# A selective scan and a mixture of experts in one kernel: gathers issued three experts ahead, a first expert begun on three of five row tiles, weights split inside the last chunk, and a re-ordered prologue

### What is the reference?

```python
def scan_block(x):                       # x: (8, 256, 128), already normalised
    xp = x @ W_xproj.T                   # 64 + 16 + 16 columns
    delta = softplus(xp[..., :64] @ W_dt.T + b_dt)
    B, C = xp[..., 64:80], xp[..., 80:]
    A = -exp(A_log)                      # (128, 16)
    for t in range(256):                 # one state of 128 x 16 per sequence
        h = h * exp(delta[t][:, None] * A) + x[t][:, None] * delta[t][:, None] * B[t]
        y[t] = (h * C[t]).sum(-1)
    return y + x * D

def expert_block(x):                     # 2048 rows, already normalised
    probs = softmax(x @ router.T)        # 8 experts, each row takes its best two
    # an expert keeps at most 640 rows; the shares of the kept ones are scaled anew
    for e in range(8):
        rows = x[rows_of_expert[e]]                      # 640 slots x 128
        h = (rows @ W_pre[e].T) * silu(rows @ W_gate[e].T)   # 640 x 512
        out[rows_of_expert[e]] += (h @ W_post[e].T) * share
```

### Which lines change?

Lines of the kernel after differ a little from those before; names are kept. In parts:

- **Prologue.** `WARM` early 20 to 24, rows 18 to 5, turned 6 to 4, gathered 4 to 8. On ACT the spreading matrix (`sel_r`) is made before the weight product is copied, and `nega` after the first turned rows.
- **First chunk.** Tiles 8 to 15 are normalised on POOL, once the low parts of chunk 0 are written; DVE has none of them left in the chunk. DVE's first recurrence stands before its second `u_step`. `DIRECT` is 3. `stack` keeps two chunks in place of four, with a wait of SP for the spreads of two chunks earlier.
- **Last chunk.** The rounding (ACT) and the low parts (POOL) of the weights of experts 0 and 1 stand between the steps of chunk 3; `win_p` has memory of its own.
- **Routing.** In `rstd2` on POOL the power comes second in place of third, and DVE waits for it alone. ACT loads the table of silu right after its last exponential.
- **Experts.** Buffers of gathered rows, row numbers, shares and results are three (`LEAD`). POOL's program is gathers 0, 1, 2, and then for each e: gathers e+3, scatters e. The waits for scatters reach back to e-3. In expert 0 PE turns three tiles, runs four units, turns the other two, makes table 2 and runs the other four; DVE writes the one-hots of expert 3 in units 4 to 7 (four in each).
- **Loops.** All eight experts are written out on every engine.

```diff
-DIRECT = 2
+DIRECT = 3
-WARM = dict(early=20, rows=18, turned=6, parts=20, rows2=46, slots=30, columns=34, gathered=4)
+WARM = dict(early=24, rows=5, turned=4, parts=20, rows2=46, slots=30, columns=34, gathered=8)
+LEAD = 3
...
-        stack = sb("stack", [P, 2, 2, T], F32R)
+        stack = sb("stack", [P, 2, 2, 2 * CH], F32R)
...
+        win_p = sb("win_p", [P, 2, 2, 2, DFF], F32R)
...
+                if c > 1:
+                    sp.wait_ge(s_dx_spread, NG * (c - 1))
+                    sp.wait_ge(s_delta_spread, NG * (c - 1))
...
-            dve.wait_ge(s_rstd, 7)
-            for j in range(2 * TPC, 3 * TPC):
-                normalise(j)
...
             def chunk(c):
                 for vv in range(UPC):
+                    if c == 0 and vv == 1:
+                        scan_step(0, 0)
                     u_step(c, vv)
-                    if c == 0 and vv == 2:
-                        for j in range(3 * TPC, NT):
-                            normalise(j)
...
-                    if vv or c:
+                    if vv > 1 or c:
...
-            dve.wait_ge(s_rstd2, NC)
+            dve.wait_ge(s_mean2, 3 * NC - 1)
...
-                if above_zero(16 * NQ * (e - 1)):
-                    dve.wait_ge(s_scattered, 16 * NQ * (e - 1))
+                if e >= LEAD:
+                    dve.wait_ge(s_weighed, NQ * (e - LEAD + 1))
+                    dve.wait_ge(s_scattered, 16 * NQ * (e - LEAD + 1))
...
                 for un in range(2 * FC):
+                    if e == 0 and un == FC:
+
+                        tokens_low(0, 0, (1,))
+                        gather_rows(LEAD - 1)
...
                     decay(c, vv)
+                    if c == NC - 1 and vv in (0, 1, 3, 4):
+
+                        e, k = ((0, 0), (0, 1), None, (1, 0), (1, 1))[vv]
+                        act.wait_ge(s_in_weights[e], 32)
+                        a.activation(win_p[:, e, 0, k], win_s[:, e, k], ACT.Copy).then_inc(s_in_high, 1)
...
+            nc.scalar.preload_act_table(ACT.Silu)
...
             pool.wait_ge(s_low, 2)
+            pool.wait_ge(s_xn, 2 * TPC)
+            pool.wait_ge(s_rstd, 7)
+            for j in range(2 * TPC, NT):
+                g.tensor_scalar(xn[:, j, :], xt[:, j, :], mv[:, j, 0:1], rstd[:, j:j + 1], ALU.subtract,
+                                ALU.mult).then_inc(s_xn, 1)
...
                     product(c, vv)
+                    if c == NC - 1 and vv in (1, 2, 4, 5):
+                        e, k = ((0, 0), (0, 1), None, (1, 0), (1, 1))[vv - 1]
+                        pool.wait_ge(s_in_high, 2 * e + k + 1)
+                        g.tensor_tensor(win_p[:, e, 1, k], win_s[:, e, k], win_p[:, e, 0, k].bitcast(F32),
+                                        ALU.subtract).then_inc(s_in_low, 1)
...
+            for e in range(LEAD):
+                gathers(e)
+            for e in range(E):
+                if e + LEAD < E:
+                    gathers(e + LEAD)
+                scatters(e)
...
+                if e == 0:
+                    turn(0, range(QA))
+                    up(0, 0, range(FC))
+                    turn(0, range(QA, NQ))
+                    table(LEAD - 1)
+                    up(0, 0, range(FC, 2 * FC))
+                else:
+                    up(e, b, range(2 * FC))
+                down(e, b, range(0, 2))
+                turn(e + 1)
+                down(e, b, range(2, 4))
+                if e + LEAD < E:
+                    table(e + LEAD)
```

278 lines of the change are left out of this document (116 added, 162 removed).

### Where does the old version spend its time?

The page is one execution under the profiler, slowest core; times in us unless marked ns, Lnnn a source line. Parts: engine busy times, 40 slices in busy tenths (PEclk is TensorE's granted clock), DMA queues, the critical chain, the costliest instruction groups (busy, mean ns, idle before and its releaser), DMA issues.

```text
span 318.8 us, 4724 instructions
## 1 busy us (share of the span) xinstructions
PE 264.2 (83%) x1446; PEld 195.3 (61%) x1446; DVE 229.7 (72%) x559; ACT 125.7 (39%) x270; POOL 211.9 (66%) x166
## 2 busy tenths in 40 slices
PE   7993999999999999987098799949994979895830
PEld 4652554545545444546066799949993969895830
DVE  4598999999999999988885376736772757552300
ACT  2573356537745533513000344325432525352310
POOL 3156977988898766753506505878688888785762
PEclk9999699999999999999679699978998898998895
DMA  7066220061024101102201203353626353432422
GB/s 224 8 153 220 66 66 1 7 158 36 0 66 100 35 0 33 33 0 68 67 0 36 49 2 124 43 141 41 143 35 144 37 147 35 75 40 28 39 26 18
DMA packets 20613, 20.26 MB, mean 64 GB/s; under 512 B 2608, under 2 KB 14704, under 8 KB 20592
## 3 DMA queue, kind: packets, MB, share of 16 engines
q1 hardware_dynamic: 13040, 14.56, 15.9%
q0 software_dynamic: 7040, 5.25, 12.9%
q10 hardware_dynamic: 512, 0.19, 0.3%
HBM read 10.75 MB, written 5.05 MB: 50 GB/s over the span
## 4 chain that ended last, share of the span: by engine, by line
PE 44%; DVE 16%; issue 12%; POOL 11%; DMA 10%; ACT 3%; POOLq 1%; SPq 1%; ACTq 0%; DVEq 0%
PE psum L1342 11%; POOL out L1218 9%; DMA out<-ring,sid 6%; PE psum L1306 6%; PE psum L1507 5%; DVE ring L505 5%; PE psum L1281 4%; PE psum L1528 4%; PE psum L1508 4%; PE psum L1509 4%; DVE ring L514 3%; DMA stack<-parts 2%; DMA wdt_s<-in_wdt 1%; DMA ring<-rows,gid 1%; PE psum L1485 1%
## 5 line engine op out<-in xcount | busy, mean ns | idle before, releaser
L1158 POOL TENSOR_TENSOR ring<-ring,cbc 128x1024 f32<-128x1024 f32 x31 | 73.6, 2375 | 20.2 <-DVE ring L514 14.0
L1218 POOL DMA_INDIRECT out<-ring,sid x40 | 63.6, 1589 | 16.8 <-issue 10.1
L514 DVE TENSOR_TENSOR_SCAN ring<-psum,ring 128x1024 f32<-128x1024 f32 x32 | 72.7, 2275 | 0.0
L1201 POOL DMA_INDIRECT ring<-rows,gid x40 | 38.8, 969 | 38.8 <-issue 22.6
L1342 PE MATMUL psum<-ring,cst 128*128 128x512 f32 x128 | 61.1, 601 | 0.4 <-POOL ring L1158 0.4
L918 ACT ACTIVATE psum<-psum,nega 128x510 f32<-128x510 f32 x64 | 39.5, 657 | 50.1 <-PE psum L1306 49.6
L1507 PE MATMUL psum<-stack 128*128 128x320 f32 x128 | 45.6, 356 | 15.4 <-DVE ring L783 15.3
L1306 PE MATMUL psum<-stack,sel_r 128*128 128x512 f32 x120 | 49.3, 500 | 8.1 <-DVE ring L514 5.7
L1034 ACT ACTIVATE ring<-psum 128x320 f32<-128x320 f32 x64 | 28.0, 438 | 64.4 <-PE psum L1509 64.0
L783 DVE TENSOR_TENSOR ring<-psum,ring 128x320 f32<-128x320 f32 x64 | 31.2, 491 | 21.4 <-ACT ring L1034 20.2
L1508 PE MATMUL psum<-stack 128*128 128x320 f32 x128 | 43.8, 342 | 0.0
(11 more groups left out here) (169 smaller groups left out, 287.8 us busy)
## 6 DMA issues: line engine op xcount, KB each, us to landing
stack<-parts SPq DMA_DIRECT2D x16, 256.0 KB, 3.8
win_s<-in_wg SPq DMA_DIRECT2D x8, 256.0 KB, 3.3
win_s<-in_w SPq DMA_DIRECT2D x8, 256.0 KB, 3.7
w_s<-in_w SPq DMA_DIRECT2D x8, 256.0 KB, 2.8
xt<-in_x SPq DMA_DIRECT2D x4, 256.0 KB, 4.5
out<-xt SPq DMA_DIRECT2D x4, 256.0 KB, 3.3
rows<-xn SPq DMA_DIRECT2D x4, 256.0 KB, 2.3
ring<-rows,gid POOLq DMA_INDIRECT x40, 2.6
```

Source lines behind the costliest of these rows:

```text
L514: v.tensor_tensor_scan(hh[:, s].rearrange("p a b -> p (a b)"), decays(c, vv), uu[:, s].rearrange("p a b -> p (a b)"), 0.0, ALU.mult, ALU.a ...
L1158: g.tensor_tensor(hc[:, s], hh[:, s], cb, ALU.mult).then_inc(s_product, 1)
L1218: g.indirect_dma_start(out=out, out_offset=bass.IndirectOffsetOnAxis(ap=sid[:, b, q:q + 1], axis=0), in_=ye[:, b, q, :], in_offset=None, c ...
```

### What were the times without the change?

| | |
|---|---|
| median of 3 runs | 320.84 us (319.1 to 321.26) |
| the profiled execution's own time | 320.61 us |
| its span, first to last instruction | 318.8 us |
| busy: PE, DVE, POOL, ACT | 264.2, 229.7, 211.9, 125.7 us |

### What was predicted before the run?

Bounds: PE/ACT chain behind zero matmuls (prologue), DVE (scan), DVE's small operations (routing), POOL's transfers (experts). -2.3 - 4.3 + 1.0 - 3.6 - 7.2 = -16.4 from span 318.8 gives 302.4, plus 1.8: 304.2 us, range 297.5 to 311.

### What happened to the run time?

The kernel now needs 5.8% less time.

The changed kernel takes 301.41 us (median of 4 runs, 301.32 to 301.59), the kernel before 321.05 beside it (319.1 to 322.33). The ratio is 0.9425, 95% interval 0.9382 to 0.9468: faster by 5.75%. The forecast was 304.2 with a range of 297.5 to 311. The profiled execution took 301.43 with a span of 299.6 and a mean granted clock of 0.949.

A forecast was written before the change was run, and what follows sets the result against it.

The forecast's parts named there:

- The prologue: Prologue: fewer zero matmuls let PE turn the first rows earlier; -2.3 us, ends -1.2 and -2.9.
- The first chunk: Scan's start: second recurrence starts earlier on DVE and all of it arrives; -4.3 us, from 2.5 to 4.8 gained.
- The normalisations on POOL: First chunk: eight normalisations take POOL 3.2 us, half and twice as ends, hidden in its idle; cost 0, end +1.
- The last chunk: End of scan: POOL's weight work makes the last products later; +1.0 us, ends 0 and 1.8.
- PE's sums and the residual wait for them: Last chunk: the mechanism by which last products about 1.0 us later were to cost that time.
- The routing: Routing: four DVE lines become short with POOL idle there; -3.6 us, ends -2.5 and -3.9.
- The experts: Experts: POOL's transfer list shortens and starts earlier; -7.2 us, 7.9 if the clock holds, 4.9 if not, ends -3 and -9.
- half of the 2.2: Experts: half of POOL's 2.2 us scattered over late row numbers and long single scatters was expected to remain.
- the front's gain is eaten: Rival, scan: PE or POOL is the bound, so the first chunk's 4.3 becomes about 0; 309.3 us, chance 0.10.
- three ahead brings POOL nothing: Rival, experts: extra gathers only move, giving -2 instead of -7.2; 309.4 us, chance 0.11.
- slower: Rival, experts: written-out loops need more instruction loads that stop PE, DVE and POOL; 335.4 us, chance 0.04.
- More than counted: Rival: full clock through prologue and expert 0, no late products; -20.6, 300.0 us, chance 0.07.

The follow-up runs named there:

- Experiment 4: Changed kernel with the old prologue zero-matmul numbers (20, 18, 6): 305.18 us; the same plus eleven zero matmuls in the first chunk's fourth step: 302.62.
- Experiment 3: Changed kernel with its first-chunk part undone: whole 305.65 us; only the eight normalisations back on DVE 305.75; only two direct steps in place of three 302.71.
- experiment 6: Changed kernel with weight splits of experts 0 and 1 moved to chunks 1 and 2: 300.86 us; with gathers of experts 3 to 7 spread: 301.06; both: 300.02.
- Experiment 1: Changed kernel with the first two experts' weights split behind the last products again: 304.31 us.
- experiment 5: Changed kernel with expert 0 turning all five tiles before its first unit: 304.09 us; with four zero matmuls per first tile instead of eight, split kept: 301.35.
- experiment 2: Changed kernel with two experts ahead in place of three (LEAD 2), expert 0 still beginning on three tiles: 306.85 us.
- gathers spread: Changed kernel with gathers of experts 3 to 7 issued 2, 5, 5, 5, 5, 3, 0, 0 before the scatters of experts 0 to 7: 301.06 us.

### Why was the prediction right, point by point?

The stages were read rightly, and all four named bounds held. One step failed in its mechanism (the last chunk) and one term was mis-sized (the experts). The sum was -16.4 and the span lost 19.2; 2.3 of the missing 2.8 are in the experts.

- *The prologue.* -2.3 forecast, -2.64 measured, at full clock. Experiment 4 shows what the forecast did not see: the 0.19 a zero matmul, on which the term rests, was for the most part the lower clock of that execution. Removing them is worth 1.1 or 2.9, by the clock that they would have had. The number fits because it was read from an execution at that clock and is compared with the same one.
- *The first chunk.* -4.3 forecast, -(6.64 - 2.64) = -4.00 measured at the second recurrence, at 22.74 against "near 22.8". By the end of the last recurrence the lead had grown to 7.18, mostly because the kernel before also had a gap on DVE later on, 0.43 at 38.85 for PE, at a granted clock of 0.55 to 0.60 from 30 to 38 us. That gap was not in the sum: "DVE has no gap from there" misread, whose 107.80 - 107.37 is this 0.43. The changed kernel's clock stays at 1.00 there; with the first-chunk part undone it is 0.54 from 30 to 34 us, and with the zero matmuls undone 0.58, so neither part is enough by itself to keep it. Experiment 3 gives the part's worth: 4.24.
- *The normalisations on POOL.* 3.2 was taken, 6.24 measured, within the ends given. The cover held: no gap on DVE.
- *The last chunk.* +1.0 forecast, +0.85 measured at the last half products. The step that failed is the mechanism: "PE's sums and the residual wait for them". PE's sums were late by about as much, but done half a microsecond before the residual add began. What the late products held up was DVE's own chain of small operations beside them. In every one of the fourteen traces the first choice's line 565 (in some under another number) ends 0.11 to 0.12 after the last half product, and the residual add starts 2.90 later, without an idle of DVE between. In the changed kernel the lateness shows as line 573's stall of 1.16 - 0.31 = 0.85; experiment 6 (weights earlier) removes the stall and the lateness together. So the size was right by another path. The rule of the Trainium skill weighed in this place, that more than one operation of the first choice would be stopped, holds: lines 573 and 565 were. Its price, the upper end of 1.8, was not paid, since line 565 was stopped for 0.92 in the kernel before as well.
- *The routing.* -3.6 forecast; -3.58 measured on the second choice's last line (156.72 to 146.80, -9.92, less the -6.34 that its first line already had). A wait behind the branch on the fullest expert grew from 0.92 to 1.25 and took 0.33 back. Experiment 1 shows the cause.
- *The experts.* -7.2 forecast, -3.26 - 6.25 = -9.51 measured; this is the term that was mis-sized. It stood between 7.9 if the clock holds and 4.9 if not. The clock held (1.00 from 159 to 187 us), and experiment 5 shows that the three tiles are why, and that they give the earlier start above all. The other 1.6: 28.04 from the first gather to the first scatter where 28.6 was reckoned, and "half of the 2.2" for late row numbers and long scatters was not paid. 4 x 6.26 + 8 x 9.37 + 6.8 = 106.8 against 106.89 measured. That POOL and not DVE's wait for landed scatters is the bound was argued; experiment 2 shows it.

Of the rivals, "the front's gain is eaten" fell with experiment 3, "three ahead brings POOL nothing" with experiment 2, "slower" with POOL's steady 0.30. "More than counted" was nearer in its number, 300.0, than the forecast of 304.2, and two of its three reasons held, the full clock through the prologue and in expert 0; the third did not, for the last chunk's cost was paid.

By undoing, the parts are worth 5.44 (three ahead), 4.24 (first chunk), 2.90 (weights), 2.68 (three tiles) and 1.2 to 3.8 (zero matmuls): 16.5 to 19.0 of the 19.6 between the medians. They need not add up, as experiment 3 shows.

### What carries over to other kernels?

Where an engine issues transfers one after another, count its whole list from the first to the last: what shortens the list or fills an earlier idle counts, and a long wait on another engine beside it may be worth nothing. Before pricing work that is moved off an engine, look at what ran beside it: of the operations moved from DVE here and of those that stayed, some took several times their length beside POOL's work, a cost that their count does not show. A duration of a matmul on zeros is a reading of the clock of that one execution; give such a term both levels as its ends.

### What did the runs show of the hardware that was not expected?

A normalisation of 128x128, 0.34 on DVE undisturbed and with one tile read from SBUF, took 2.08 beside a POOL product of 2.37. A small operation of DVE that was stopped so, line 565 of the first choice, ended 0.11 to 0.12 after POOL's did in all fourteen traces. On POOL the normalisation takes 0.78, twice the 0.40 of a two-input one of the same size. PE's clock in the prologue differs between executions that are alike up to that point: after an idle of 1.10 the eighteen zero matmuls took 2.14, after 1.02 and 1.36 they took 3.43 and 3.40, and after 1.41 (gathers spread) the pair on the first weights took 0.49, as after 1.10, and not 0.79; the length of the idle alone does not decide it, and what does stays open. By the Trainium skill, TensorE: Matmul & The Clock Gate, section "Part 1: The HAM clock gate", the monitor behind the clock looks at activity in a free-running window that is not reset when a kernel starts; that would make the same work meet either level, and no run here shows the monitor. Single scatters took 1.8 to 2.1 in place of 1.55, one in the changed kernel and three with the gathers spread; whether DVE's work beside them is the cause was not tried.
